# Slot numbers inside the node rows, PSUM banks handed over by halves, and a longer slot pipeline in a graph network kernel

**Profile.** One profiled execution on the slowest core, in us unless ns is written; L12 is line 12 of the kernel. 1 busy time (PEld: TensorE's weight loads), 2 busy tenths in 40 slices (PEclk: granted clock), 3 DMA queues, 4 the chain that ended last, 5 costly groups with the idle time before them and its releaser, 6 DMA issues. The chain is left out here.

```text
span 8044.4 us, 104388 instructions
## 1 busy us (share of the span) xinstructions
PE 5777.1 (72%) x26988; PEld 4303.3 (53%) x26988; DVE 5052.0 (63%) x13127; ACT 4097.6 (51%) x8982; POOL 3830.5 (48%) x3414
## 2 busy tenths in 40 slices
PE   0794069889999799577669968899685880483087
PEld 0784047666766577455556645777454550252054
DVE  6100357877777511487547788657787973574398
ACT  0353347777777522144556635556443883354233
POOL 0757767666666276212877501036311227203677
PEclk9997579999999888688889978999887895687588
DMA  4674666666666455375768756787566875796586
GB/s 53 194 241 155 208 182 225 220 220 220 215 222 227 146 193 193 125 237 196 258 234 261 231 178 222 277 277 257 170 232 218 318 261 195 259 328 210 204 315 243
DMA packets 751452, 1774.26 MB, mean 221 GB/s; under 512 B 159564, under 2 KB 345170, under 8 KB 750766
## 3 DMA queue, kind: packets, MB, share of 16 engines
q1 hardware_dynamic: 574366, 1505.15, 53.3%
q0 software_dynamic: 126016, 255.86, 11.9%
q10 hardware_dynamic: 50768, 9.83, 1.0%
HBM read 894.27 MB, written 884.01 MB: 221 GB/s over the span
## 5 line engine op out<-in xcount | busy, mean ns | idle before, releaser
L1885 POOL TENSOR_TENSOR nodes_x<-nodes_x,bp_all 128x512 f32<-128x512 f32 x196 | 248.8, 1271 | 1368.6 <-DVE nodes_x L1985 1207.1
L1560 POOL DMA_INDIRECT first_got<-sums,first_xw_in x392 | 402.8, 1028 | 437.5 <-PE first_ps_t L1586 325.5
L1123 DVE SCALAR_TENSOR_TENSOR sum_run<-sum_run,not_first_d,sum_rows 128x256 f32<-128x256 f32 x588 | 286.1, 487 | 336.3 <-ACT sum_rows L1093 318.2
L1632 PE MATMUL first_ps_h<-wa,first_at 128*128 128x264 f32 x1568 | 391.2, 405 | 102.1 <-DVE first_x_in L1745 85.0
L1621 PE MATMUL first_ps_h<-w,first_zt 128*128 128x256 f32 x1568 | 453.8, 413 | 0.0
L1893 PE MATMUL gat_f_node_h<-w,nodes_t 128*128 128x256 f32 x1536 | 442.0, 411 | 0.0
L1038 POOL DMA_INDIRECT sum_rows<-h3b,loc x196 | 191.1, 975 | 489.6 <-POOLq L177 430.2
L1632 PEld LDWEIGHTS first_ps_h<-wa,first_at 128*128 128x128 f32 x1568 | 303.7, 199 | 169.3 <-issue 66.1
L1146 PE MATMUL sum_carry<-sum_run,carry_mat_d 128*128 128x256 f32 x6 | 3.0, 603 | 535.3 <-DVEq L1126 535.3
L1893 PE MATMUL gat_s_node_h<-w,nodes_t 128*128 128x256 f32 x1080 | 371.8, 476 | 0.0
L1644 PE MATMUL first_ps_h<-wb,first_bt 128*128 128x264 f32 x1568 | 367.0, 388 | 6.3 <-ACT first_h2a_out L1705 5.0
(11 more groups left out here) (476 smaller groups left out, 18208.8 us busy)
## 6 DMA issues: line engine op xcount, KB each, us to landing
sums<-sum_run SPq DMA_DIRECT2D x112, 896.0 KB, 4.2
x<-first_x_out SPq DMA_DIRECT2D x196, 512.0 KB, 6.6
first_xw_in<-xw SPq DMA_DIRECT2D x98, 528.0 KB, 4.7
h2a<-first_h2a_out SPq DMA_DIRECT2D x98, 528.0 KB, 7.5
h2b<-first_h2b_out SPq DMA_DIRECT2D x98, 528.0 KB, 5.6
project_x<-in_x SPq DMA_DIRECT2D x98, 512.0 KB
xw<-project_rows SPq DMA_DIRECT2D x98, 512.0 KB, 3.2
first_x_in<-in_x SPq DMA_DIRECT2D x98, 512.0 KB, 5.8
```

The costliest lines, as they stand in the source:

```text
L1123: st.then(nc.vector.scalar_tensor_tensor(run[:, s, j, :], prev, t["not_first"][:, g * GE + j:g * GE + j + 1], rows[:, u, j, 0:D], ALU.mult ...
L1560: nc.gpsimd.indirect_dma_start(out=got[:, b, j, :], out_offset=None, in_=sums[:, :], in_offset=bass.IndirectOffsetOnAxis(ap=xw_in[:, b, j, ...
L1632: last = nc.tensor.matmul(ps_h[:, j, 0:RW], at[:, s, c, j * P:(j + 1) * P], wa[:, c, :], start=c == 0, stop=c == 1)
L1885: nc.gpsimd.tensor_tensor(x, x, bp_all[:, None, :].broadcast_to([P, self.M, D]), ALU.add).then_inc(self.x3_biased, 1)
```

**Timings so far.**

- time, median of 3 runs: 8050.63 us (8042.82 to 8053.69)
- the profiled execution's own time: 8046.19 us
- its span in the profile: 8044.4 us
- TensorE, matmuls: busy 5777.1 us (72%)
- VectorE: busy 5052.0 us (63%)
- ScalarE: busy 4097.6 us (51%)
- GpSimd: busy 3830.5 us (48%)
- device memory: 894.27 MB read, 884.01 MB written, 221 GB/s over the span
- mean granted TensorE clock: 0.859 of full speed

**Computes.**

```python
x = layernorm(x + L0(x, edge_index, edge_weight))    # graph convolution 256->256, then a two-layer head
x = layernorm(x + L1(x, edge_attr_64, src, dst))     # edge attention, 8 heads
x = layernorm(x + L2(x, edge_index))                 # two attention layers with self-loops, 4 heads, relu between
x = layernorm(x + L3(x, edge_index, edge_weight))    # two blocks x + relu(conv(layernorm(x))), then x @ Wp.T + bp
```

**Change tried.** Three things are changed.

1. The rows of `x1` in device memory get eight more columns. Column 256 is first filled with the node's own number, and `place_slots` scatters the slot number there. `project_edges`, which gathers the `x1` row of every edge's source, takes the number from the row that has landed. `find_slots` and its table are gone.
2. In `first_pass` the residual is added in two halves of two banks each, and the products wait for single halves or banks of `ps_h` where they waited for a whole group.
3. In `NodeLayers` the transposes of the second norm come two slots after it where they came one slot after, the later steps move back by one or two slots, buffers are deeper, and two slots are added, one in each of the two fetch stages.

```diff
-        node_tab_d = dram("node_tab_d", (NP, 2), I32)
-        x1, x3 = dram("x1", (NP, D)), dram("x3", (NP, D))
+        x1, x3 = dram("x1", (NP, RW)), dram("x3", (NP, D))
...
+                    nc.gpsimd.iota(aux1[:, :, 0].bitcast(I32), [[1, NT]], base=0, channel_multiplier=NT).then_inc(aux_set, 1)
+                    nc.gpsimd.memset(aux1[:, :, 1:AUX], 0.0).then_inc(aux_set, 1)
...
+                    act.wait_ge(aux_set, 5)
+                    act.dma_start(x1.rearrange("(p t) c -> p t c", p=P)[:, :, D:RW], aux1[:, :, :]).then_inc(aux_stored, 16)
+                    act.wait_ge(aux_stored, 32)
...
-                        out=node_tab_d[:, :], out_offset=bass.IndirectOffsetOnAxis(ap=t["scatter_idx"][:, c:c + 1], axis=0),
-                        in_=row[:, c, :], in_offset=None, bounds_check=NP - 1, oob_is_err=False).then_inc(written[n % 7], 16)
+                        out=x1[:, :], out_offset=bass.IndirectOffsetOnAxis(ap=t["scatter_idx"][:, c:c + 1], axis=0),
+                        in_=row[:, c, :], in_offset=None, element_offset=D, bounds_check=NP - 1, oob_is_err=False).then_inc(written[n % 7], 16)
...
-        def find_slots(ph, t):
-                for c in range(n * batch, (n + 1) * batch):
-                    nc.gpsimd.indirect_dma_start(
-                        out=loc2[:, c, :], out_offset=None, in_=node_tab_d[:, :],
-                        in_offset=bass.IndirectOffsetOnAxis(ap=t["gather_idx"][:, c:c + 1], axis=0)).then_inc(landed[n % 7], 16)
...
-                nc.gpsimd.tensor_copy(t["loc"][:, :], loc2[:, :, 0]).then_inc(moved, 1)
...
             # project_edges
-                rows, own = ph.sb("rows", [P, 2, GE, D]), ph.sb("own", [P, 2, GE, D])
+                rows, own = ph.sb("rows", [P, 2, GE, RW]), ph.sb("own", [P, 2, GE, RW])
...
+                        if g >= 2:
+                            pool.wait_ge(placed, g - 1)
...
+                            dve.wait_ge(landed[s], 16 * GE * (k + 1))
+                            nc.vector.tensor_copy(t["loc"][:, bass.ds((2 * k + s) * GE, GE)], rows[:, s, :, D].bitcast(I32)).then_inc(placed, 1)
...
             # first_pass
-                        sp.dma_start(over_nodes(x1)[:, bass.ds(g * GN, GN), :], x1_out[:, b, :, :]).then_inc(x1_stored[b], 16)
+                        sp.dma_start(over_nodes(x1)[:, bass.ds(g * GN, GN), 0:D], x1_out[:, b, :, :]).then_inc(x1_stored[b], 16)
...
                     def product_z(k, u):
-                        upto(pe, b_taken, k, GN * (g - 6), GN * NG)
                         for j in range(GN):
+                            upto(pe, b_taken, k, GN * (g - 7) + j + 1, GN * NG)
...
-                        last.then_inc(z_made, 1)
+                            if j % 2 == 1:
+                                last.then_inc(z_made, 1)
...
                     def product_a(k, u):
-                        upto(pe, r1_done, k, g + 5, NG)
                         for j in range(GN):
+                            if j % 2 == 0:
+                                upto(pe, r1_done, k, 2 * (g + 4) + j // 2 + 1, 2 * NG)
...
                     def residual(k, u):
-                        dve.wait_ge(z_made, g + 1)
-                        nc.vector.tensor_tensor(x_in[:, b, :, :], ps_h[:, :, 0:D], x_in[:, b, :, :], ALU.add).then_inc(r1_done, 1)
-                        dve.wait_ge(r1_done, g + 1)
+                        for h in range(2):
+                            dve.wait_ge(z_made, 2 * g + h + 1)
+                            nc.vector.tensor_tensor(x_in[:, b, 2 * h:2 * h + 2, :], ps_h[:, 2 * h:2 * h + 2, 0:D], x_in[:, b, 2 * h:2 * h + 2, :],
+                                                    ALU.add).then_inc(r1_done, 1)
+                        dve.wait_ge(r1_done, 2 * (g + 1))
...
             # NodeLayers
-            SLOTS = NT // 2 + 11
-            X3, X4, X5 = 10, 4, 2
+            SLOTS = NT // 2 + 13
+            X3, X4, X5 = 13, 6, 3
...
-                for g in self.group(n, 5):
+                for g in self.group(n, 6):
                     pe.wait_ge(self.ln7.normed, g + 1)
...
-                    transposes(ps_t[1], self.y7[:, g % 2, :, :]).then_inc(self.turned7, 1)
+                    transposes(ps_t[1], self.y7[:, g % 3, :, :]).then_inc(self.turned7, 1)
...
             # slot_pass, kind "gat_in"
-                        straight(SG, [(lambda k, u: find_step(pool, U * k + u), 0), (add_bias, 0)], U)
-                        find_end(pool)
+                        in_slots(pool, SG, [(add_bias, 0)], U)
...
-                    fetch_rows(f"{name}_f", h[:, :], from_src, nodes, 48)
+                    fetch_rows(f"{name}_f", h[:, :], from_src, nodes, 49)
```

More of the change, by code:

```diff
@@ L392, in sort @@
                 pair_loaded, paired, pair_stored = ph.sem("pair_loaded"), ph.sem("paired"), ph.sem("pair_stored")
-                aux = ph.sb("aux", [P, NT, AUX])
+                aux, aux1 = ph.sb("aux", [P, NT, AUX]), ph.sb("aux1", [P, NT, AUX])
                 aux_set, aux_stored = ph.sem("aux_set"), ph.sem("aux_stored")
@@ L468, in _ @@
                     act.dma_start(xw.rearrange("(p t) c -> p t c", p=P)[:, :, D:RW], aux[:, :, :]).then_inc(aux_stored, 16)
-                    act.wait_ge(aux_stored, 16)
+                    act.wait_ge(aux_set, 5)
+                    act.dma_start(x1.rearrange("(p t) c -> p t c", p=P)[:, :, D:RW], aux1[:, :, :]).then_inc(aux_stored, 16)
+                    act.wait_ge(aux_stored, 32)
                 @block.tensor
@@ L522, in marks @@
                 first_key = ph.sb("first_key", [P, P])
-                fill = ph.sb("fill", [P, NT, 2], I32)
                 zeros = ph.sb("zeros", [P, D])
@@ L531, in _ @@
                 def _(pool):
-                    nc.gpsimd.iota(fill[:, :, 0], [[1, NT]], base=0, channel_multiplier=NT).then_inc(filled, 1)
-                    nc.gpsimd.memset(fill[:, :, 1], 0).then_inc(filled, 1)
                     nc.gpsimd.iota(column[:, :], [[1, ET]], base=0, channel_multiplier=0).then_inc(numbered, 1)
@@ L543, in _ @@
                             sp.dma_start(raw[:, n, o, :], sorted_words[o, off:off + EP].rearrange("(p t) -> p t", p=P)).then_inc(loaded, 16)
-                    sp.wait_ge(filled, 3)
-                    sp.dma_start(node_tab_d.rearrange("(p t) c -> p t c", p=P), fill[:, :, :]).then_inc(written, 16)
+                    sp.wait_ge(filled, 1)
                     for r in range(0, 2 * P, P):
                         sp.dma_start(sums[EP + r:EP + r + P, :], zeros[:, :]).then_inc(written, 16)
-                    sp.wait_ge(written, 48)
+                    sp.wait_ge(written, 32)
                 @block.tensor
@@ L622, in place_slots @@
         def place_slots(ph, t, fields):
-            row = ph.sb("slot_row", [P, ET, 2], I32)
+            row = ph.sb("slot_row", [P, ET, 2])
             numbered = ph.sem("slot_numbered")
@@ L631, in begin @@
             def begin(pool):
-                nc.gpsimd.iota(row[:, :, 0], [[1, ET]], base=NP, channel_multiplier=ET).then_inc(numbered, 1)
-                nc.gpsimd.memset(row[:, :, 1], 0).then_inc(numbered, 1)
+                nc.gpsimd.iota(row[:, :, 0].bitcast(I32), [[1, ET]], base=NP, channel_multiplier=ET).then_inc(numbered, 1)
+                nc.gpsimd.memset(row[:, :, 1], 0.0).then_inc(numbered, 1)
                 pool.wait_ge(numbered, 2)
@@ L663, in place_slots @@
             return begin, step, end
-        def find_slots(ph, t):
[L668 to L675, removed]
-                for c in range(n * batch, (n + 1) * batch):
-                    nc.gpsimd.indirect_dma_start(
-                        out=loc2[:, c, :], out_offset=None, in_=node_tab_d[:, :],
-                        in_offset=bass.IndirectOffsetOnAxis(ap=t["gather_idx"][:, c:c + 1], axis=0)).then_inc(landed[n % 7], 16)
-            def end(pool):
-                for b in range(7):
-                    pool.wait_ge(landed[b], 16 * ET // 7)
-                nc.gpsimd.tensor_copy(t["loc"][:, :], loc2[:, :, 0]).then_inc(moved, 1)
-                pool.wait_ge(moved, 1)
-            return step, end
         def projection(ph, ps_t, ps_h, made):
@@ L1285, in project_edges @@
                 ps_t, ps_o, ps_f, ps_e = (ph.ps(n, [P, 2, 512]) for n in ("ps_t", "ps_o", "ps_f", "ps_e"))
-                rows_free = ph.sem("rows_free")
+                rows_free, placed = ph.sem("rows_free"), ph.sem("placed")
                 landed = [ph.gather_sem("landed0"), ph.gather_sem("landed1")]
@@ L1404, in store_own @@
                         sp.wait_ge(own_landed[s], 16 * GE * (k + 1))
-                        sp.dma_start(by_edge(x1_own)[:, bass.ds((2 * k + s) * GE, GE), :], own[:, s, :, :]).then_inc(own_stored[s], 16)
+                        sp.dma_start(by_edge(x1_own)[:, bass.ds((2 * k + s) * GE, GE), :], own[:, s, :, 0:D]).then_inc(own_stored[s], 16)
                     def store_ft(k, s):
@@ L1614, in product_z @@
                         if isinstance(k, int):
-                            upto(pe, r1_done, k, g, NG)
```

(28 more changed lines are left out.)

**Predicted.** Transfers were to limit the pass between the attention layers, a loop through ScalarE and VectorE the first node pass, and VectorE was busiest in the sums. 8050 - 98 - 45 - 20 + 5 = 7892 us; predicted 7895, between 7840 and 7960.

**Effect.** Change in run time: -1.2%.

The changed kernel takes 7950.77 us (7939.31 to 7960.13) beside 8049.38 us of the kernel before: a ratio of 0.9884, interval 0.9872 to 0.9897, 99 us less. Its profiled execution has a span of 7945.6 us.

A forecast was written before the change was run, and what follows sets the result against it.

The forecast's parts named there:

- All three gains: Pass between the attention layers 95 to 100 us, first node pass 45 us, weighted sums with node slots perhaps 20 us.
- The pass without the gathers: Between first and second attention layers: GpSimd keeps only its additions, transfers become the limit, gain 95 to 100 us.
- The forecast's 305 us: Pass between the attention layers: four full edge arrays moved; passes moving three and five take 216 and 389 us.
- the bound by transfers: Pass between the attention layers: with the gathers deleted, transfers become the limit, at about 305 us.
- The halves and single banks in the first node pass: Remove perhaps half of TensorE's 85.0 us residual wait, much of its 43.4 us bank wait; loop absorbs part: 45 us.
- The longer node pipeline: Weighted sums with node slots: TensorE's 127.0 us wait mostly slack; later transposes return perhaps 20 us after added fetch slots.
- The costs of 5 us: Second fill of 32-byte pieces during the sort, shorter x1 stores, 28 small VectorE copies: about 5 us together.
- The way in which the time might have ended slower: Second fill ends the sort, 1,056-byte rows lengthen x1 stores and gathers: over 150 us lost, about 8070 us; slower 0.03.

**Why the prediction was right on the direction and the range, and where its terms were too large.**

The kernel became 99 us faster (8049.38 to 7950.77 us, ratio 0.9884 with an interval of 0.9872 to 0.9897). Forecast were 155 us: 7895 us, between 7840 and 7960. The main cause is the one that was named: the 196 small gathers for slot numbers have left GpSimd's queue in the pass between the first and second attention layers, and this pass went from 418.2 to 350.0 us, 68 of the 99 us. Before, GpSimd began its addition to a group of rows 2.1 to 4.0 us after TensorE's transposes, behind gathers; now it begins 0.1 us after them. Done alone, this part made the kernel 53 us faster (interval of the ratio 0.9913 to 0.9955), and in its profile this pass was 50 us shorter although TensorE's granted clock was lower there than before (0.84 against 0.86; with all parts it was 0.90). The new waits in the first node pass alone gave 22 us (0.9964 to 0.9983), the longer node pipeline alone 6 us, not clear of zero (0.9982 to 1.0001). Together that is 81 us beside 93 by the ratio; the intervals leave room for the rest. The result lies 9 us inside the upper end of the range. All three gains were put too high, so the range held by its width and not by its terms.

**The pass without the gathers was to become about 98 us shorter, "so the transfers become the limit"; it became 68 us shorter.** (The forecast's 305 us belong to a stretch of 406 us without the ends of the stage; for the whole stage they mean about 320 us, and it took 350.0.) This step failed. When the longest queue is emptied, the next limit need not be the next busiest resource. Here it was a loop through two buffers for the normed rows: norm and read-out on ScalarE, products of 5.5 us and then transposes on TensorE, GpSimd's addition of 2.4 us, the store's issue and 2.8 us until it has landed, and only then the norm two groups later. That is 14.2 us for two groups in the timeline of the changed kernel, and 350.0 us for 49 groups come to 14.3. ScalarE waits 91 us for this store. That wait was already in the profile before, 47 times and 163 us in all:

```profile
ACT gat_in_out_x L1472 <- DMA x_in<-gat_in_out_x: 163.3, 47, 4.3
```

The forecast does not name it, and most of the loop does not depend on the gathers (with them two groups took 17.1 us). Four buffers for the normed rows alone gained nothing (353.5 us in the pass). SyncE issues the store of the projected rows, which has two buffers as well, behind the store that waits for GpSimd; ScalarE now waited 54 us for that one, and two groups still took 13.6 us. With four buffers, and the store of the projected rows issued earlier and ahead of the other, the pass took 286.6 us and the kernel 7880.61 us (ratio to the kernel before 0.9795), with transfers at 362 GB/s over the pass. So the error was not the bound by transfers, which lies even lower than forecast, but the loops that kept the kernel from reaching it.

**The halves and single banks in the first node pass were to give 45 us; they gave 27 us of this pass with all parts, 18 us alone.** (Profiles of the same code differ by up to 8 us in this pass, so the two may well be the same gain.) That a chain from ScalarE's last copy through the norm factors and the third sum to the residual would absorb a part was said; its share was taken too small. The wait of 43 us for the last bank went away and that for the residual rose from 85 to 116 us: TensorE mostly arrives earlier at the same wait, and all its waits in the pass together fell only from 148 to 117 us. What makes the chain long was not in the forecast at all. VectorE's factors and sums stand still while GpSimd adds the bias to 1024 columns, and halving the residual does nothing about that. With GpSimd's addition left out the wait fell from 116 to 37 us, and the pass was 103 us shorter than with it. VectorE never waited for that addition's rows in the profile; its own busy time in the pass fell from 1292 to 1159 us.

**The longer node pipeline was to give 20 us; alone it gave 6 us, an interval that holds zero.** The reading behind the term, that VectorE (busy 364 of 422 us in one of the weighted sums) sets their pace and TensorE's wait is mostly slack, fits the outcome and should have led to a smaller number; no run takes work off VectorE there, so it stays argued. In the sums of the second layer the transposes' wait of 127 us became 23, and a wait of 104 us appeared at the products behind them. The two additional slots moved node work to the fetch stages, where TensorE is busy 86% of the time, before and after: the three sums are 9, 4 and 5 us shorter, the two fetches 8 and 10 us longer, which adds up to nothing.

**The costs of 5 us do not show.** The stages up to the first projection, with the sort and the second fill (which takes the place of a fill of the table that is gone), took 227.8 us, and 228.3 to 230.6 in kernels without it; with the slot numbers alone the first node pass with the shorter stores takes 1723.3 us against 1725.1, and the projection of the edges with the small copies 625.7 against 630.2. The way in which the time might have ended slower, a second fill that ends the sort and dense stages stretched by the longer rows, did not come about.

**What to carry to other kernels.**

Before a queue is emptied, list the loops that close through a pair of buffers in the same stage (writer, readers, store landed, writer) and add up their durations, with the work that stands ahead of each step in its engine's program (here the products ahead of the transposes, the longest member); the longest loop is what the stage falls to, and a wait for a store that is there already names it. Look at what stands ahead of each store in its issuing queue: a store that is ready but behind one that waits closes a loop of its own, and deepening the buffer of the first merely hands the wait on. A wait that is shortened at one end of a loop shows up at the other end; the gain is what the loop as a whole loses.

**What the runs showed of the hardware that was not expected.**

A VectorE operation with two inputs in SBUF can stand still for the whole of a GpSimd operation. In the changed kernel a third sum (VectorE's addition of 128x1024 elements in the first node pass) that otherwise takes 1.22 us took 3.98 us, and ended 1.1 us after GpSimd's addition did:

```profile
1815.74 3.98 DVE L1747 TENSOR_TENSOR first_r<-first_h2b_out,first_x 128x1024 f32<-128x1024 f32 x1 [0.23 <-DVE again L1709]
```

```profile
1816.24 2.39 POOL L1549 TENSOR_TENSOR first_x<-first_x,gat_all 128x1024 f32<-128x1024 f32 x1
```

Even the norm factors of 128x4 took up to 3.0 us instead of 0.16; without GpSimd's addition their longest was 0.24 us. The profile counts this as busy time of VectorE, not as a wait, so it is found by the spread between median and maximum of equal instructions. The Trainium skill states on the page "SBUF — State Buffer", section "Who interferes with whom", that a VectorE instruction with two SBUF inputs contends with a GpSimd instruction that reads SBUF, and it calls the ports they share an exclusive lock. These runs agree: the longest third sum and the longest norm factors, 4.0 and 3.0 us, fell to 1.23 and 0.24 us when GpSimd's operation was taken away.
